# Issuing the transfers of the score maxima from GpSimd, and reordering the sync queue's stores and stack loads

**Profiler page.** One profiled execution on the slowest core, in us unless ns is written; L12 is line 12 of the kernel. 1 busy time (PEld: TensorE's weight loads), 2 busy tenths in 40 slices (PEclk: granted clock), 3 DMA queues, 4 the chain that ended last, 5 costly groups with the idle time before them and its releaser, 6 DMA issues. The chain is left out here.

```text
span 1311.1 us, 24712 instructions
## 1 busy us (share of the span) xinstructions
PE 1049.0 (80%) x9225; PEld 741.8 (57%) x9225; DVE 767.5 (59%) x2444; ACT 594.8 (45%) x910; POOL 81.7 (6%) x117
## 2 busy tenths in 40 slices
PE   3898752878879568999998626788887879999997
PEld 1576531535457457999997302232232338999996
DVE  7884441767643656655555335777777646555653
ACT  2554341534645334454542504455654655445541
POOL 3334300000000100000000100000000000000000
PEclk9898895989989887999999858798898998999998
DMA  4104064010022200000000470000000000000001
GB/s 102 17 1 133 25 187 128 5 37 20 5 61 73 65 0 1 1 1 1 1 1 1 129 198 14 2 2 3 26 26 3 4 3 1 1 1 1 1 1 33
DMA packets 51819, 43.22 MB, mean 33 GB/s; under 512 B 6795, under 2 KB 49144, under 8 KB 51704
## 3 DMA queue, kind: packets, MB, share of 16 engines
q1 hardware_dynamic: 51704, 41.65, 11.8%
HBM read 26.18 MB, written 14.02 MB: 31 GB/s over the span
## 5 line engine op out<-in xcount | busy, mean ns | idle before, releaser
L1672 DVE SCALAR_TENSOR_TENSOR r_z<-ps,r_comb,r_z 128x128 f32<-128x128 f32 x512 | 159.4, 342 | 169.6 <-issue 136.4
L1447 PEld LDWEIGHTS ps<-e_w,r_ht 128*128 128x128 f32 x2048 | 247.7, 191 | 10.8
L1447 PE MATMUL ps<-e_w,r_ht 128*128 128x128 f32 x2048 | 248.4, 275 | 0.0
L1232 DVE TENSOR_REDUCE cb_mx<-ps 128x2 f32<-128x1024 f32 (+1 forms) x192 | 175.2, 951 | 80.8 <-PE ps L971 79.7
L1447 PE MATMUL ps<-r_xs,e_w 128*128 128x512 f32 x768 | 212.4, 413 | 0.0
L1530 ACT ACTIVATE r_ht<-ps 128x1024 f32<-128x1024 f32 x128 | 129.7, 1023 | 178.5 <-PE ps L1447 176.5
L1447 PEld LDWEIGHTS ps<-r_xs,e_w 128*128 128x128 f32 x768 | 137.7, 193 | 23.5
L971 PE MATMUL ps<-qs,ks 64*128 64x128 bf16 (+4 forms) x840 | 100.3, 288 | 12.6 <-DVE cb_mx L1232 8.7
L971 PE MATMUL ps<-ks,qs 61*128 61x512 bf16 (+4 forms) x672 | 100.8, 327 | 9.4 <-DVE cb_mx L1232 4.9
L1215 ACT ACTIVATE xn<-ps 128x1024 f32<-128x1024 f32 (+3 forms) x80 | 65.2, 819 | 53.4 <-PE ps L971 52.8
L1215 ACT ACTIVATE cb_pt<-ps 128x1024 f32<-128x1024 f32 (+3 forms) x64 | 52.2, 819 | 79.6 <-PE ps L971 79.6
(11 more groups left out here) (316 smaller groups left out, 1580.9 us busy)
## 6 DMA issues: line engine op xcount, KB each, us to landing
f_w<-in_L_ffn_w SPq DMA_DIRECT2D x16, 512.0 KB, 7.7
scratch<-ab_mixed SPq DMA_DIRECT2D x48, 128.0 KB, 2.4
qs<-scratch SPq DMA_DIRECT2D x64, 96.0 KB, 2.5
ks<-scratch SPq DMA_DIRECT2D x64, 96.0 KB, 2.5
scratch<-cb_mixed SPq DMA_DIRECT2D x48, 128.0 KB, 2.4
x<-n_L_attn_a_hidden_states SPq DMA_DIRECT2D x4, 256.0 KB, 3.8
qs<-scratch_max SPq DMA_DIRECT2D x64, 6.0 KB
la_raw<-in_L_ffn_w SPq DMA_DIRECT2D x1, 1024.0 KB, 8.7
```

The source lines that it names most:

```text
L1232: dve.tensor_reduce(mx[:, k % 2, kc, 2 * pair:2 * pair + 2, q % 4], ps[:, bank:bank + 2, 0:n], AX.X, ALU.max).then_inc(a_used, 1)
L1447: mm = lambda o, l, r, a=True, z=True: pe.matmul(o, l, r, start=a, stop=z)
L1672: dve.scalar_tensor_tensor(z[:, ti, :], ps[:, 4 + k % 2, P * i:P * i + P], comb[:, n % 2, i, e // EG, e % EG:e % EG + 1], z[:, ti, :], ALU ...
```

**Old kernel.**

| what | value |
|---|---|
| time, median of 3 runs | 1316.1 us (1313.82 to 1318.08) |
| the profiled execution's own time | 1312.86 us |
| its span | 1311.1 us |
| busy PE / PEld / DVE / ACT / POOL | 80% / 57% / 59% / 45% / 6% |
| granted TensorE clock, mean | 0.907 of full speed |
| DMA queue q1 | 51704 packets, 41.65 MB, 11.8% of 16 engines' span |

**Reference program.**

```python
    x = x + _L0_attn_a_ref(_layernorm(x, axis=-1), ...)
    x = x + _L0_ffn_ref(_layernorm(x, axis=-1), ...)
    x = x + _L0_attn_b_ref(_layernorm(x, axis=-1), ...)     # the first block concerned
    x = x + _L0_ffn_ref(_layernorm(x, axis=-1), ...)
    x = x + _L1_attn_a_ref(_layernorm(x, axis=-1), L1_attn_a_W)
    x = x + _L1_ffn_ref(_layernorm(x, axis=-1), ...)
    x = x + _L1_attn_b_ref(_layernorm(x, axis=-1), ...)     # the second block concerned
    x = x + _L1_ffn_ref(_layernorm(x, axis=-1), ...)

    # inside _L0_attn_b_ref
    def _attend(q, k, v, mask):
        scores = jnp.einsum('bhqd,bhkd->bhqk', q, k) * HEAD_DIM ** (-0.5)
        scores = jnp.where(mask[None, None], -jnp.inf, scores)
        w = jax.nn.softmax(scores, axis=-1)
        return jnp.einsum('bhqk,bhkd->bhqd', w, v)

    # inside _L1_attn_b_ref
    scores = jnp.einsum('bqhd,bkhd->bhqk', q * scale, k) + bias
    attn_weights = jax.nn.softmax(scores, axis=-1)
    attn_output = jnp.einsum('bhqk,bkhd->bqhd', attn_weights, v)
```

**Modification.** GpSimd issues the three transfers of each chunk's maxima, after its four additions of the output bias. The sync queue keeps the stores and the stacks. It issues the first halves of all four groups of batch 0 between `store(0)` and `store(1)`, and the last two groups' stacks wait only for the scores that free their ring slot. All waits between the transfers of the maxima stay as they were.

```diff
             store(0)
-            stack(0, 0)
+            for gi in range(NG):
+                stack(gi, 0)
             store(1)
-            for gi in range(1, NG):
-                stack(gi, 0)
             for gi in range(NG):
                 stack(gi, 1)
             store(2)
             store(3)
-            for gi in range(NG, RING):
+            for gi in range(NG, 2 * NG):
+                if gi >= RING:
+                    sp.wait_ge(scored, last_step[gi - RING] + 1)
                 stack(gi, 0)
                 stack(gi, 1)
-            for k, (gi, b, gr, c) in enumerate(chunks):
-                if 2 * NG < k <= 2 * NG + 2 * NG - RING:
-                    later = RING + k - 2 * NG - 1
-                    sp.wait_ge(scored, last_step[later - RING] + 1)
-                    stack(later, 0)
-                    stack(later, 1)
-                sp.wait_ge(max_step, 3 * k + 3)
-                if k:
-                    sp.wait_ge(max_stacked, 32 * k)
-                sp.dma_start(scratch_max[k].rearrange("r p q -> p r q"), np3[:, k % 2, :, :]).then_inc(max_stored, 16)
-                sp.wait_ge(max_stored, 16 * k + 16)
-                by_head = scratch_max[k].rearrange("r (h o i) q -> o r h (i q)", o=2, i=4)
-                for odd in range(2):
-                    at = HALF * odd + ROW_MAX
-                    sp.dma_start(qs[at:at + 3, gi % RING, :, cols(c)], by_head[odd]).then_inc(max_stacked, 16)
-            sp.wait_ge(max_stacked, 32 * len(chunks))
 
         @block.gpsimd
         def _(pool):
@@
+            for k, (gi, b, gr, c) in enumerate(chunks):
+                pool.wait_ge(max_step, 3 * k + 3)
+                if k:
+                    pool.wait_ge(max_stacked, 32 * k)
+                pool.dma_start(scratch_max[k].rearrange("r p q -> p r q"), np3[:, k % 2, :, :]).then_inc(max_stored, 16)
+                pool.wait_ge(max_stored, 16 * k + 16)
+                by_head = scratch_max[k].rearrange("r (h o i) q -> o r h (i q)", o=2, i=4)
+                for odd in range(2):
+                    at = HALF * odd + ROW_MAX
+                    pool.dma_start(qs[at:at + 3, gi % RING, :, cols(c)], by_head[odd]).then_inc(max_stacked, 16)
+            pool.wait_ge(max_stacked, 32 * len(chunks))
```

**Estimate beforehand.** The prediction took the sync queue, not TensorE or VectorE, to bound the kernel at one place in both attention stages. Savings of 25 + 22 + 2 = 49 us, less 5 us for longer trips: 1316 - 49 + 5 = 1272 us, range 1257 to 1294.

**Effect.** The kernel now needs 4.2% less time.

The changed kernel takes 1261.0 us (median of 4 runs, 1258.46 to 1263.59), before 1315.9 us (4 runs). The ratio is 0.9583, with a 95% interval of 0.9555 to 0.961: 54.9 us faster. The forecast was 1272 us, 1257 to 1294.

A forecast was written before the change was run, and what follows sets the result against it.

The forecast's parts named there:

- The main cause: Both attention stages: TensorE waits 29.5 and 26.9 us for chunk 0's maxima, ready early but queued behind sync-queue stores and stacks.
- forecast 25 us for the first wait: First attention stage: first block starts near 196 us instead of 221 us, about 25 us saved.
- The second block, forecast 22 us: Second attention stage: 22 us saved on its 26.9 us wait for chunk 0's maxima.
- The 3.2 us wait for a stack: TensorE's stack wait: issuing first halves first removes most of it, counted as 2 us saved.
- GpSimd's trip, estimated 2 to 3 us longer on a base of 6.7 us: Maxima's store, landing and loads: 6.7 us on the sync queue, 2 to 3 us more on GpSimd beside stack traffic.
- The 5 us taken off for 15 longer trips in each block: Later chunks' round trips, 15 per stage, become longer; they have slack, but 5 us of the gain is deducted.
- the way to the slow side: 30 later chunks: trips 4 us beyond slack starve VectorE, losing 120 us against 49, 1387 us; chance of slower 0.05.
- the gain did not vanish later: Stages after each attention stage: each waits for this one, so nothing later catches up and the savings add to 49 us.

**Why the prediction was right, and where it was not.**

**The main cause: right.** The prediction had TensorE held up by the order of the sync queue and not by any work. Before the change one queue issued, in order, 96 stores and stack loads of about half a microsecond each and only then the maxima of the first chunk. These had been ready at 185.75 us, with 52 of the 96 still to be issued, and were sent at 215.67. TensorE stood still for 29.5 us in the first attention block and for 26.9 us in the second. With the maxima issued from GpSimd these waits are 0.9 and 0.8 us, 54.6 us less together, and the kernel is 54.9 us faster. That it is this queueing two runs show from both sides. With the stores and stacks merely reordered and the maxima left behind them, the waits stayed at 59.3 us and the time at 1320.3 us. With everything left on the one queue but the first four chunks' transfers pulled ahead in it, the time fell to 1286.8 us. That 54.6 and 54.9 are so close is in part chance: the first block gained 32.0 us, more than its wait lost, and the second 21.8, less than its wait lost.

**The first block, forecast 25 us for the first wait: right in size, with two misses that cancel.** The forecast had the first scores near 196 us; they start at 194.79, 26.3 us earlier than before. It took the maxima to be ready at 185.75 us, as before. In the trace of the changed kernel they are ready at 188.09: the block begins 0.6 us later, and from 5 to 35 us after its start TensorE's granted clock was 0.84, where it had been 0.93. The trip that follows was put some 3 us too long, as told below. The slower clock there is not the reordering's doing: with the reordering alone the clock was 0.93 and the maxima were ready 34.7 us after the block's start, as before.

**The second block, forecast 22 us: the size is luck.** The prediction gave no working for it. The block gained 21.8 us, but its first scores start at 734.92 us against 792.67, and since the block begins 31.7 us earlier, 26.0 of it belong to this block. Some 4 us are given back later, which the prediction did not have. From the first scores to the block's end the same 2584 matmuls kept TensorE busy 236.9 us, before 231.2, at a granted clock of 0.88 against 0.91. In three traces in which this block's work is the same (the changed kernel, the one with the reordering undone, the one with the tie of the late stacks put back), its length goes with that clock: 334.2 us at 0.86, 332.7 at 0.88 and 331.3 at 0.89 over the whole block. By these traces the 4 us are in large part the clock. No run isolates this, nor whether the change causes the lower clock.

**The 3.2 us wait for a stack: right that it goes, wrong why.** The prediction gave it to the first halves of all groups going first, and took 2 us for it. That step failed. With that reordering alone the wait was still 3.2 us, and with the reordering undone in the changed kernel the time was 1260.0 us, unchanged. The wait belonged to group 6's stack, near the middle of the first block, which the sync queue issued at 285.29 us only after the maxima of chunk 8. Without that tie it is issued at 229.73. With the tie put back the kernel took 1265.3 us, and a wait of 4.3 us returned. So the change has two causes, not one, and the second is worth about 4 us, not 2. The 95% intervals of the two times overlap a little, so the returned wait is surer than the 4 us.

**GpSimd's trip, estimated 2 to 3 us longer on a base of 6.7 us: too much.** A trip is the store of a chunk's maxima, the wait for it to land, and the two loads. From the start of the store to the first score it took 6.40 and 7.29 us in the two blocks, on the sync queue 5.38 and 5.66. The real addition is 1.0 and 1.6 us; the estimate of 2 to 3 came from no row. The base was too long as well. It gave the store's issue the 0.7 us of a load, where it took 0.43. It took 2.1 us, the first block's longest wait for a store to land, where this one was 1.74. And it let TensorE start 2.5 us after both loads were issued, where it was 1.64. The prediction also called 217.8 us the first transfer of maxima; that is the first load, and the store before it was sent at 215.67. Part of the addition goes with the stack traffic that now runs beside it: GpSimd's wait for the store to land was 2.13 and 2.89 us in the first trips of the blocks and 1.43 us in most of those made after that traffic. The Trainium skill, page DMA: Bandwidth & Descriptors, section Specifications, has about 1 us to the first byte for a DMA issued by GpSimd and about 0.6 us for one issued by the sync engine. This case agrees in sign and nearly in size: the small store lands in a median of 1.7 us from GpSimd and 1.4 us from the sync engine, 0.3 us apart where the page has 0.4.

**The 5 us taken off for 15 longer trips in each block: too much.** TensorE's four waits for maxima in the changed kernel are 2.8 us in all, the two first ones included, so the later trips cost 1.1 us. With each of the 32 trips lengthened by a second store the kernel lost 13.4 us, where 2.3 us for each, as its trace has it, would have been 74. So the way to the slow side, every later trip on the path, is closed for a trip of this length, but the slack isn't endless: the windowed block's first chunks follow so closely that in the trace that block alone lost 10.2 us.

The forecast came out 11 us too high. It had 25 + 2 us for the first block, where 32.0 were measured, and 22 for the second, where it was 21.8. That is 5 us of the 11: 1.8 for the first wait, as the first scores start 26.8 us earlier counted from the block's start, and 3.2 for the rest of the block, where the late stack is the only cause that a run shows. Another 5 us are those taken off for lost slack. About 1 us lies between the medians, 54.9 us apart, and the two profiled executions, 53.5 apart.

**Why the gain did not vanish later: right.** The rest of the kernel waits for each attention block as a whole, and its length is unchanged: between the two blocks 335.7 us against 336.0.

**What to carry to other kernels.**

Read one long wait for a small transfer together with the issuing queue: when the data was ready, what the queue issued until then, and how many issues stood ahead. A queue that waits and issues in order ties its transfers together though their data has nothing to do with each other. Try the order first: here it gave 29 of the 55 us without a second queue. For a dependent round trip (store, wait, load) between bulk transfers try a queue of its own. Here it was worth a slower trip, since the later trips had slack, and a run with every trip lengthened measures how much.

**What the runs showed of the hardware that was not expected.**

GpSimd's steady issues were no burden. In the changed kernel's tile view of the maxima's transfers (ns min/median/max, first and last start):

```profile
L963 POOL DMA_DIRECT2D qs<-scratch_max x64: 558/562/575, 191.2 to 1005.9; - x64
L958 POOL DMA_DIRECT2D scratch_max<-ab_np x16: 532/532/716, 188.4 to 326.3; - x16
```

Issuing one of these loads takes 562 ns on GpSimd and took 698 ns on the sync queue before the change; issuing the store takes 532 ns, on the sync queue 313 ns. The two loads and the store together are 1.66 us on GpSimd and 1.71 us on the sync queue. What grew is the wait for the store to land, 60.0 us over 32 trips against 41.3 us, 0.6 us a trip.

Small transfers also kept moving while another queue kept the DMA engines busy: with the engines' share at 0.64, between 200 and 218 us, GpSimd's trips started about 7 us apart, and its waits for a store to land were 2.1 to 2.8 us, where 1.43 us is usual without that traffic. The Trainium skill, page DMA: Bandwidth & Descriptors, section Queues, rings and completion order, says that each DMA engine takes turns, packet by packet, between the queues that have work for it. This trace agrees as far as it goes, since those waits stayed under 3 us and no trip waited for the stack traffic as a whole.

A short pause of TensorE may cost more than itself. In the windowed block the same matmuls kept it busy for 164.1 us at a mean granted clock of 0.94 in the changed kernel. With the late stacks tied again, where it waited once for 4.3 us, they took 167.7 us at 0.91. With every trip doubled they took 168.6 us at 0.91, and with all transfers on the one queue and the first trips pulled ahead 174.7 us at 0.88. These are single traces, and no run isolates the pauses from the rest.
